# Key exponentials turned in 32x32 blocks on VectorE and put together by DMA, in a linear-attention layer

**Trace summary.** The page is one execution under the profiler, slowest core; times in us unless marked ns, Lnnn a source line. Parts: engine busy times, 40 slices in busy tenths (PEclk is TensorE's granted clock), DMA queues, the critical chain, the costliest instruction groups (busy, mean ns, idle before and its releaser), DMA issues. The chain is left out here.

```text
span 1551.8 us, 22766 instructions; the slowest of 8 cores (1541.6 to 1551.8 us)
## 1 busy us (share of the span) xinstructions
PE 1411.1 (91%) x7466; PEld 1068.0 (69%) x7466; DVE 1250.5 (81%) x2349; ACT 1041.1 (67%) x1793; POOL 916.1 (59%) x835
## 2 busy tenths in 40 slices
PE   7599999999999999999999999999998378984798
PEld 6467777777777777777777777777776356662586
DVE  2478899999989998999999999989987468984621
ACT  3577777777777777777777777777775345563510
POOL 0377777777777777777777777777776122232210
PEclk9799999999999999999999999999999579987899
DMA  8311111111111111111111111111100400125111
GB/s 263 99 41 55 55 55 56 68 42 41 42 42 44 53 42 41 42 47 63 42 42 42 42 47 50 41 42 42 37 5 1 156 27 28 35 91 192 63 53 42
DMA packets 30809, 89.64 MB, mean 58 GB/s; under 512 B 3938, under 2 KB 10916, under 8 KB 29412
## 3 DMA queue, kind: packets, MB, share of 16 engines
q1 hardware_dynamic: 30692, 88.19, 17.3%
HBM read 78.74 MB, written 9.44 MB: 57 GB/s over the span
## 5 line engine op out<-in xcount | busy, mean ns | idle before, releaser
L448 POOL TENSOR_TENSOR a_q_sm<-a_q_sm,a_q_inv 128x512 f32<-128x512 f32 x256 | 277.1, 1083 | 266.8 <-DVE a_q_inv L711 266.7
L459 POOL TENSOR_TENSOR a_q_T_lo<-a_q_raw,a_q_T_hi 128x512 fp32r<-128x512 f32 x256 | 342.0, 1336 | 0.2 <-ACT a_q_raw L633 0.2
L525 PE MATMUL a_qT_and_c<-a_k_expT,a_ctxT 128*128 128x512 f32 x512 | 262.1, 594 | 0.0
L612 ACT ACTIVATE a_k_exp<-a_k_bank,a_k_neg 128x1024 f32<-128x1024 f32 x126 | 142.1, 1128 | 97.6 <-DVE a_k_neg L693 97.6
L632 ACT CAST a_q_T_hi<-a_qT_and_c 128x512 fp32r<-128x512 f32 x256 | 151.1, 590 | 74.6 <-PE a_qT_and_c L532 65.2
L698 DVE TENSOR_REDUCE a_q_max<-a_q_bank 128x8 f32<-128x512 f32 x256 | 171.4, 669 | 34.1 <-PE a_q_bank L91 34.0
L701 DVE TENSOR_TENSOR a_q_sm<-a_q_bank,a_q_max 128x512 f32<-128x512 f32 x256 | 177.0, 692 | 8.8
L622 ACT ACTIVATE a_q_sm<-a_q_sm 128x512 f32<-128x512 f32 x256 | 163.9, 640 | 17.4 <-DVE a_q_sm L701 14.0
L691 DVE TENSOR_REDUCE a_k_max<-a_k_bank 128x1 f32<-128x1024 f32 x126 | 151.4, 1202 | 28.0 <-PE a_k_bank L91 28.0
L707 DVE TENSOR_REDUCE a_q_sum<-a_q_sm 128x8 f32<-128x512 f32 x256 | 173.2, 677 | 0.5 <-ACT a_q_sm L622 0.5
L532 PE MATMUL a_qT_and_c<-a_ident,a_q_sm 128*128 128x128 f32 x1024 | 155.8, 275 | 5.1 <-ACT a_q_raw L633 5.1
(11 more groups left out here) (270 smaller groups left out, 3128.3 us busy)
## 6 DMA issues: line engine op xcount, KB each, us to landing
a_ctx<-in_ctx_dram SPq DMA_DIRECT2D x32, 512.0 KB, 4.4
a_x<-in_x_dram SPq DMA_DIRECT2D x32, 512.0 KB, 3.6
a_ctxT<-in_ctx_T_dram SPq DMA_DIRECT2D x32, 512.0 KB, 3.3
b_wq_raw<-in_L_xattn_Wq_dram SPq DMA_DIRECT2D x8, 512.0 KB, 10.7
wo_raw<-in_L_xattn_Wo_dram SPq DMA_DIRECT2D x4, 1024.0 KB, 11.4
sign_raw<-in_L_ffn_sign_dram SPq DMA_DIRECT2D x4, 1024.0 KB, 20.7
kv_ctxT<-in_ctx_T_dram SPq DMA_DIRECT2D x8, 256.0 KB, 5.6
x_scratch<-a_o SPq DMA_DIRECT2D x4, 512.0 KB, 3.8
```

The costliest lines, as they stand in the source:

```text
L448: nc.gpsimd.tensor_tensor(sm, sm, q_inv[s % 2][:, :].unsqueeze(2).to_broadcast([P, H0, D0]), ALU.mult).then_inc(q_normed, 1)
L459: nc.gpsimd.tensor_tensor(lo[:, :, cols], q_raw[m % 2][:, :, :], hi[:, :, cols].bitcast(F32), ALU.subtract).then_inc(q_low, 1)
L525: nc.tensor.matmul(c_bank[:, :], ctxT[i % 2][:, m], k_expT[s % NKX][:, :], start=(m == 0), stop=(m == KT - 1)).then_inc(c_step, 1)
```

**Starting point.**

| | before |
|---|---|
| median time (3 runs) | 1555.77 us |
| profiled execution, span of its slowest core | 1551.8 us |
| TensorE busy over the span | 1411.1 us (91%) |
| VectorE busy | 1250.5 us (81%) |
| ScalarE busy | 1041.1 us (67%) |
| GpSimd busy | 916.1 us (59%) |
| DMA engines busy in the middle of the first layer | about 0.14 of the time, 45 GB/s |

**Task.**

```python
qh = einsum('bcn,oc->bon', layernorm(x), Wq).reshape(b, 8, 64, n)   # 512 = 8 heads x 64 rows, n = 1024
kh = einsum('bcn,oc->bon', ctx, Wk).reshape(b, 8, 64, n)
vh = einsum('bcn,oc->bon', ctx, Wv).reshape(b, 8, 64, n)
qh = softmax(qh, axis=-2) * 64 ** -0.5
kh = softmax(kh, axis=-1)
context = einsum('bhdn,bhen->bhde', kh, vh)
out = einsum('bhde,bhdn->bhen', context, qh).reshape(b, 512, n)
out = einsum('bcn,oc->bon', out, Wo) + bo
x = x + out / max(norm(out, axis=1), 1e-12) * g * sqrt(128)
```

**Modification.** The keys are no longer turned by TensorE. VectorE turns each 128x1024 tile of key exponentials in 32x32 blocks, within its partitions; 16 DMA copies a batch (512-byte pieces, 128 KB each) then bring the blocks to the partitions where the product wants them, and ScalarE's copy out of PSUM goes. The columns of a turned key tile come in another order, which the copy of the product undoes. The bank that the key turns used becomes a second bank for queries. GpSimd adds x, in one operation a batch in place of two halves on VectorE. The negation of the maxima is folded into the reductions, and the moments are written in place without a copy. `q_T` is stored by tiles of positions, and the loads and pieces are put at other steps.

```diff
 AT = {
-    "ctx_high": -15, "ctx_low": -12, "x_stats": -7, "x_scale": -7, "xn": -6, "xn_low": -4, "key0": -8, "key1": -6,
-    "key2": -3, "key3": -2, "key_exp0": -7, "key_exp1": -4, "key_exp2": -3, "key_exp3": -1, "key_sums": 6,
+    "ctx_load": -30, "x_load": -11, "ctxT_load": -7, "shuffle": -4, "x1_store": 19,
+    "ctx_high": -18, "ctx_low": -16, "x_stats": -7, "x_scale": -7, "xn": -6, "xn_low": -4, "key0": -12, "key1": -10,
+    "key2": -8, "key3": -6, "key_exp0": -11, "key_exp1": -9, "key_exp2": -7, "key_exp3": -5,
+    "key_turn0": -10, "key_turn1": -8, "key_turn2": -6, "key_turn3": -4, "key_sums": 6,
     "c_copy": 8, "mix": 9, "scale_mix": 10, "out0": 11, "take0": 11, "out1": 13, "take1": 12, "sums": 14,
-    "norm_floor": 14, "norm_power": 14, "spread": 15, "scale_out": 15, "add_x": 20, "see_x1": 20,
+    "norm_floor": 14, "norm_power": 14, "spread": 15, "scale_out": 15, "add_x": 18, "see_x1": 19,
 }
...
-        q_bank, kx_bank = psum("q_bank"), psum("kx_bank")
+        q_bank = [psum(f"q_bank{r}") for r in range(2)]
...
+            def shuffle_k(i):
+
+                done(sp, k_turned, T0 * i + T0 - 1)
+                done(sp, c_step, KT * (i - 2) + KT - 1)
+                for g in range(QUADS):
+                    for a in range(QUADS):
+                        sp.dma_start(k_expT[i % 2][g * QUAD:(g + 1) * QUAD, :, a * P:(a + 1) * P],
+                                     k_blocks[a * QUAD:(a + 1) * QUAD, g::QUADS].rearrange("p m t i -> p m (t i)")
+                                     ).then_inc(k_shuffled[i % 2], 16)
...
+            def add_x(i):
+                o = o_sb[i % 2][:, :]
+                done(pool, o_scaled, 2 * i + 1)
+                nc.gpsimd.tensor_tensor(o, x_sb[i % NX][:, :], o, ALU.add).then_inc(x1_made, 1)
...
-                done(pe, q_less, s - 1)
-                product(nc, q_bank[:, :], [a[:, m * P:(m + 1) * P] for a in xn_hl[i % 2]],
+                done(pe, q_less, s - 2)
+                product(nc, q_bank[s % 2][:, :], [a[:, m * P:(m + 1) * P] for a in xn_hl[i % 2]],
                         [a[:, :] for a in wqT], True, True).then_inc(q_ready, 1)
-
-            def turn_k(s):
...
-                for t in range(T0):
-                    mm = nc.tensor.transpose(kx_bank[:, t * P:(t + 1) * P], k_exp[i % 2][:, t, m * P:(m + 1) * P],
-                                             ident[:, :])
-                mm.then_inc(kx_turned, 1)
...
                 if m == 0:
                     landed(pe, ctxT_loaded, i)
+                    shuffled(pe, i)
                     done(pe, c_copied, i - 1)
-                done(pe, kx_stored, s)
-                nc.tensor.matmul(c_bank[:, :], ctxT[i % 2][:, m], k_expT[s % NKX][:, :], start=(m == 0),
+                nc.tensor.matmul(c_bank[:, :], ctxT[i % 2][:, m], k_expT[i % 2][:, m], start=(m == 0),
                                  stop=(m == KT - 1)).then_inc(c_step, 1)
...
-            def copy_kx(s):
-                done(act, kx_turned, s)
-                done(act, c_step, s - NKX)
-                nc.scalar.copy(k_expT[s % NKX][:, :], kx_bank[:, :]).then_inc(kx_stored, 1)
...
-                nc.vector.tensor_reduce(k_max[:, t:t + 1], key_bank(i, t)[:, :], AX.X, ALU.max).then_inc(k_maxed, 1)
-                done(dve, k_maxed, T0 * i + t)
-                nc.vector.tensor_scalar(k_neg[:, t:t + 1], k_max[:, t:t + 1], -1.0, None, ALU.mult).then_inc(k_negated, 1)
+                nc.vector.tensor_reduce(k_neg[:, t:t + 1], key_bank(i, t)[:, :], AX.X, ALU.max, negate=True).then_inc(k_maxed, 1)
+
+            def turn_k(i, t):
+                done(dve, k_exped, T0 * i + t)
+                if t == 0:
+                    shuffled(dve, i - 1)
+                nc.vector.transpose(k_blocks[:, :, t], k_exp[t % NKE][:, :].rearrange("p (b n) -> p b n", n=QUAD)).then_inc(k_turned, 1)
...
-            def add_x(i, half):
-                o = o_sb[i % 2][:, half * HALF:(half + 1) * HALF]
-                done(dve, o_scaled, 2 * i + half)
-                nc.vector.tensor_tensor(o, x_sb[i % NX][:, half * HALF:(half + 1) * HALF], o, ALU.add).then_inc(x1_made, 1)
...
-                nc.vector.bn_aggr(x1_mv[:, :], x1_stats[:, :, :]).then_inc(x1_aggregated, 1)
-                done(dve, x1_aggregated, i)
-                nc.vector.tensor_copy(keep[:, i:i + 1, :], x1_mv[:, :].unsqueeze(1))
+                nc.vector.bn_aggr(keep[:, i], x1_stats[:, :, :])
...
-    nc = _bacc.Bacc("TRN2", target_bir_lowering=False, num_devices=CORES)
+    nc = _bacc.Bacc("TRN2", target_bir_lowering=False, num_devices=CORES, dynamic_dma_scratch_size=1024)
```

More of the change, by code:

```diff
@@ L106 @@
 AT = {
-    "ctx_high": -15, "ctx_low": -12, "x_stats": -7, "x_scale": -7, "xn": -6, "xn_low": -4, "key0": -8, "key1": -6,
-    "key2": -3, "key3": -2, "key_exp0": -7, "key_exp1": -4, "key_exp2": -3, "key_exp3": -1, "key_sums": 6,
+    "ctx_load": -30, "x_load": -11, "ctxT_load": -7, "shuffle": -4, "x1_store": 19,
+    "ctx_high": -18, "ctx_low": -16, "x_stats": -7, "x_scale": -7, "xn": -6, "xn_low": -4, "key0": -12, "key1": -10,
[2 rows of a table added]
     "c_copy": 8, "mix": 9, "scale_mix": 10, "out0": 11, "take0": 11, "out1": 13, "take1": 12, "sums": 14,
-    "norm_floor": 14, "norm_power": 14, "spread": 15, "scale_out": 15, "add_x": 20, "see_x1": 20,
+    "norm_floor": 14, "norm_power": 14, "spread": 15, "scale_out": 15, "add_x": 18, "see_x1": 19,
 }
+QUAD = 32
+QUADS = P // QUAD
+BLOCKS = DM // QUAD
 def done(eng, sem, event):
@@ L140, in __init__ @@
         self.x, self.ctx, self.ctxT = sb("x0", [P, DM]), [sb(f"ctx{r}", [P, DM]) for r in range(2)], sb("ctxT0", [P, KT, P])
-        self.k_exp = sb("k_exp1", [P, T0, DM])
-        self.wv_rows = self.k_exp[:, 0, 0:T0 * P].rearrange("p (t c) -> p t c", c=P)
-        self.woT = self.k_exp[:, 1, 0:T0 * P].rearrange("p (t o) -> p t o", o=P)
+        self.k_expT = sb("k_expT1", [P, KT, HD0])
+        self.wv_rows = self.k_expT[:, 0].rearrange("p (t c) -> p t c", c=P)
+        self.woT = self.k_expT[:, 1].rearrange("p (t o) -> p t o", o=P)
         self.weights_loaded, self.x_loaded, self.ctxT_loaded = sem("weights_loaded"), sem("x_loaded0"), sem("ctxT_loaded0")
@@ L300, in layer0_attention @@
         o_bank = [psum(f"o_bank{r}") for r in range(2)]
-        NX, NKX, NSM = 4, 3, 4
+        NX, NKE, NKS, NSM = 4, 2, 3, 4
         ident = sb("ident", [P, P])
@@ L319, in layer0_attention @@
         ln_stats, ln_mv, ln = sb("ln_stats", [P, 2, 6]), sb("ln_mv", [P, 2]), sb("ln", [P, 4])
[L320 to L324, removed]
+        k_neg, k_inv = sb("k_neg", [P, T0]), sb("k_inv", [P, T0])
+        k_sum = [sb(f"k_sum{r}", [P, T0]) for r in range(NKS)]
+        k_exp = [sb(f"k_exp{r}", [P, DM]) for r in range(NKE)]
+        k_blocks = sb("k_blocks", [P, BLOCKS, T0, QUAD])
+        k_expT = [sb("k_expT0", [P, KT, HD0]), opening.k_expT]
+        q_neg, q_sum, q_inv = ([sb(f"{name}{r}", [P, H0]) for r in range(2)] for name in ("q_neg", "q_sum", "q_inv"))
         q_sm = [sb(f"q_sm{r}", [P, HD0]) for r in range(NSM)]
-        q_raw = [sb(f"q_raw{r}", [P, T0, P]) for r in range(2)]
-        q_T = [both(f"q_T{half}", [P, T0, HALF]) for half in range(2)]
+        q_raw = [sb(f"q_raw{r}", [P, HD0]) for r in range(2)]
+        q_T = [both(f"q_T{half}", [P, KT // 2, T0, P]) for half in range(2)]
         c_sb = sb("c_sb", [P, HD0])
@@ L333, in layer0_attention @@
         o_sb = [sb(f"o{r}", [P, DM]) for r in range(2)]
-        x1_stats, x1_mv = sb("x1_stats", [P, 2, 6]), sb("x1_mv", [P, 2])
+        x1_stats = sb("x1_stats", [P, 2, 6])
         s_load, s_ident, s_const, s_gain = opening.weights_loaded, sem("ident_made"), sem("consts_made"), sem("gain_scaled")
@@ L348, in layer0_attention @@
         mix_high, x1_seen = sem("mix_high"), sem("x1_seen")
-        k_ready, k_maxed, k_negated, k_exped = sem("k_ready"), sem("k_maxed"), sem("k_negated"), sem("k_exped")
+        k_ready, k_maxed, k_exped, k_turned = sem("k_ready"), sem("k_maxed"), sem("k_exped"), sem("k_turned")
+        k_shuffled = ring("k_shuffled", 2)
         q_ready, q_maxed, q_less, q_exped, q_summed, q_inverted, q_normed, q_turned, q_stored, q_low = (
@@ L354, in layer0_attention @@
                              "q_stored", "q_low"))
[L355 to L359, removed]
+        c_step = sem("c_step")
+        out_made, o_taken, n_ready, n_floored, n_powed, n_spread, o_scaled, x1_made = (
+            sem(n) for n in ("out_made", "o_taken", "n_ready", "n_floored", "n_powed", "n_spread", "o_scaled", "x1_made"))
         block = ctx.enter_context(nc.Block())
@@ L387, in layer0_attention, with shuffled, load_ctx, load_x @@
         key_exps = [f"key_exp{t}" for t in range(T0)]
+        key_turns = [f"key_turn{t}" for t in range(T0)]
+        def shuffled(eng, i):
+            if i >= 0:
+                eng.wait_ge(k_shuffled[i % 2], 16 * QUADS * QUADS * (i // 2 + 1))
         @block.sync
         def _(sp):
-            def store_x1(i):
-                sp.wait_ge(x1_made, 2 * i + 2)
```

(94 more changed lines are left out.)

**Estimate beforehand.** VectorE was to become the bound at about 4.15 us a step: 0.26 us x 256 steps saves 66 us, less some 6 us for the first batch's wait, giving 1495 us, 8 times in 10 1448 to 1560.

**Effect.** Slower: a run takes 17.7% more time than it did.

The changed kernel takes 1829.66 us (median of 5 runs, 1826.82 to 1847.15) against 1555.77 us before: a ratio of 1.177, 95% interval 1.175 to 1.180; ratios, here and below, leave out slow executions, in which a die ran longer at a lower clock. The profiled execution has a span of 1824.7 us on its slowest core.

The account below looks back on a forecast made before the run.

Parts of the forecast that it names:

- TensorE sets the step before, and the change takes some 0.55 us from it: First attention: TensorE, busy 585.8 of 600 us, loses 0.45 us a step of key turns and 0.10 of bank wait.
- VectorE stays at 4.0 to 4.1 us of work a step: First attention: VectorE loses x additions and moments copy, gains block turns at 0.60 us a step, and becomes the bound.
- The 0.26 us a step counted off for the copy of the moments: VectorE in the first attention: dropping the moments copy, 2.07 us a batch, saves 0.26 us a step.
- Moves are waited for once, by the first batch: First attention: only the first batch waits for its moved keys, giving some 6 us back.
- the four steps between the last block turn and TensorE's use: First attention, each batch: about four steps lie between the last key turn and its use, as room for the move.
- the rival at 1620 us: Key moves land 4 us late in each of 32 batches, costing 128 us, near 1620 us; slower overall given 0.13.
- The rival's upper bound of 45 us: Key move of 2 MB a batch: eight times the 5.6 us landing of 256 KB, 45 us if nothing overlapped.
- The step falls to VectorE's work, 4.15 us: First attention: the step falls from 4.41 us to VectorE's work with a few waits, about 4.15 us, saving 66 us.

**Why the prediction was wrong.**

I forecast 1495 us, a gain of 4%; the kernel became 17.7% slower. The main cause: the moves of the turned keys take 12.6 us a batch, the schedule leaves them 6 to 9 us, and all engines wait for the rest: first VectorE, which may not overwrite the tile that the copies still read, and behind it TensorE. With only 4 of the 16 copies a batch the kernel took 1570.89 us in place of 1829.66, 1.010 times the kernel before; with the full moves and the key work four steps earlier it came to 1.020 times the kernel before in place of 1.177.

- **TensorE sets the step before, and the change takes some 0.55 us from it.** Right. TensorE's need was forecast at 3.86 us a step; where the waits are away it is busy 3.90 us of a step of 4.32, against 4.31 of 4.41 before. The wait for the one query bank, 14.2 us in 600, is 0.0 with two banks.
- **VectorE stays at 4.0 to 4.1 us of work a step.** Right: 4.01 us, with a block turn at 1.24 us where 1.20 was estimated from a reduction of the same size. The 0.26 us a step counted off for the copy of the moments were not VectorE's own work, though: the copy ran 2.07 us where GpSimd was busy and 0.17 where it was not.
- **Moves are waited for once, by the first batch.** This is the step that failed. I counted 6 us, once; measured are 8.3 us in every batch, and 16 us more at the start. I set the move against the four steps between the last block turn and TensorE's use, kept its lateness as the rival at 1620 us, and missed two things in the diff. First, the block tile exists once: the first turn of the next batch stands two steps, not four, behind the move, and it overwrites what the copies still read. VectorE reached it 6.2 us after the move began and stood 6.5 us. Second, four steps in the table are not four steps of time between two engines: VectorE works a step behind TensorE, and the last turn stands at the end of its step, so only two of TensorE's steps lie between. With the first turn put two steps later (1716.14 us, 1.103 times the kernel before), VectorE no longer waited, but TensorE wanted the moved keys 8.9 us after the move began and stood 5.7 us.
- **What a late move costs.** The rival priced it as its own lateness, 4 us a batch. Measured are 8.3 us a batch (43.8 against 35.5). In the batch looked at, VectorE's 6.5 us become 8.6 on TensorE, as the query exponential and ScalarE's copy of the product stand in line behind the turn. After that pause TensorE runs at half clock: five of its products of 512 columns start 0.43 us apart in place of 0.23, so the 5.7 us from 732.99 to 738.67 us hold work for about 3 us (an estimate from these two spacings). The sum comes out: 9.6 us of pause on average and some 2.7 of slower work, less 4.1 that TensorE saves (8 steps of 0.41 of work and 0.10 of waiting), make 8.2 us, again an estimate. The Trainium skill, "TensorE: Matmul & The Clock Gate", section "What's actually happening", gives 1.2 GHz as the level after idleness; the trace agrees, with 0.50 granted behind the pause of 8.6 us.
- **The size of the move.** The rival's upper bound of 45 us, eight times the landing of one large copy, was far off: the 16 copies overlap, and 2 MB took 12.6 us, about 200 GB/s in the middle of the move.
- **The step falls to VectorE's work, 4.15 us.** Missed too, by less. With no wait on moves left the kernel was still 2.0% slower than before; with ScalarE's copy of the product one step earlier as well it was 1.2% faster, at 4.32 us a step. VectorE is then 93% busy; of its 44 us of idleness in 600, 25 are spent on GpSimd's addition of x (5.2 in the changed kernel as it was, so the shifted table has a part in it). That addition, done alone in the kernel before, made it 1.4% slower, although, with the copy of the moments gone as well, VectorE had 74 us less to do in 600. I had counted only GpSimd's busy time for it, not that VectorE's next statistics wait for it in line. How the change would do with x added on VectorE was not tried, nor were the parts that have no term in the forecast (`q_T` stored by tiles, the smaller DMA scratch) tried alone.

**What to carry to other kernels.**

When work goes to DMA, look for two deadlines: who reads the result first, and who next overwrites the source. Measure both windows in the trace, from the engine that starts the move to the engine that needs it, and not in steps of a table; two engines can be a step or more apart. A wait in an in-order engine is paid by all that stands behind it, so its price is read at the engine that sets the pace, with the lower clock after a pause added.

**What the runs showed of the hardware.**

- Copies inside SBUF, 16 of 128 KB between groups of 32 partitions, ran at 196 to 211 GB/s with the DMA engines 0.90 to 0.95 busy, with pieces of 512 bytes and of 4 KB alike (12.6 and 11.9 us for 2 MB). SyncE's queue took mostly 0.63 to 0.66 us for each such copy, 4 in a row or 16, so it is open whether the issues or the bytes held the rate. The Trainium skill, "DMA: Bandwidth & Descriptors", section "Rules for kernel authors", says that transfers to separate halves of the partitions share the same 16 engines and gain nothing side by side, and advises one transfer over 128 partitions. The trace agrees that copies to 32 partitions load all the engines (0.90 to 0.95 busy on average of 16); one wide copy was not tried.
- In the kernel before, a VectorE copy of two numbers a partition took 2.07 us. In 29 of 32 batches it began beside a subtraction of 2.4 us on GpSimd and ended 0.01 to 0.03 us behind it; in the other three no operation of GpSimd was running beside it, and it took 0.17 us. So it waited for GpSimd, though no wait is shown. Without that copy and with the two additions on GpSimd VectorE was busy 74 us less in 600, and nothing was gained.
- TensorE's pause of 8.6 us was followed by 8 us at granted clock 0.50 (1.2 GHz); with pauses of 2 us a batch the mean clock of the stretch stayed at 0.97 to 1.00.
